# Reordering the second chunk of a fused transformer kernel: the last pair's addition ahead of the middle rows' normalising, weighing steps between the last transposes, output banks swapped

## The chip, the cores and the metric

The kernel runs on the 8 cores of one Trainium2 chip. Each core runs the same program on its own data and exchanges nothing with the others. The metric is the device time of the slowest core in microseconds (us). Five engines work side by side, each on its own queue of instructions, in order: TensorE (PE, matmuls and transposes, results go to PSUM), VectorE (DVE), ScalarE (ACT), GpSimd (POOL), SyncE (SP, which issues the DMAs). They meet through semaphores. PSUM has 8 banks of 128 x 512 floats here, `ps[:, bank, :]`.

## The reference

Input x is 2 x 1024 x 128, all in float32. Four residual blocks follow one another, each on a layer-normalised x:

```
x = x + attn_a(layernorm(x))   # 16 heads of 64, band of +-16 tokens, relative keys, softmax
x = x + ffn(layernorm(x))      # sigmoid(xr @ W_r) * (relu(xk @ W_k)^2 @ W_v)
x = x + attn_b(layernorm(x))   # 16 heads of 8: elu+1 on q and k; rotated scores / plain scores; times v
x = x + ffn(layernorm(x))
```

In the feed-forward block xr and xk mix each token with the one before it. In `attn_b` every row attends to all 1024 rows, so its keys and values are needed for the whole sequence. A core computes the first two blocks and the keys for all 1024 tokens of its batch and the rest for its own quarter of 256.

## The kernel before, in words

The banded attention is worked in two chunks (`c` = 0, 1) of 512 tokens, and in each over 8 pairs of heads (`p` = 0 to 7). Pairs are numbered `n = 8c + p`, so the second chunk has pairs 8 to 15. For one pair:

- `proj` (L653, L657) makes queries and keys on TensorE, `scores` (L674) the banded scores, in bank 5 or 6.
- `add_relative` on VectorE adds the relative scores (L1330, "the addition") and takes the maximum over each row (L1334). GpSimd subtracts it (L451, `sub_max`). ScalarE takes the exponential (L1054, `exp_s`). VectorE sums it and takes the reciprocal (L1339, L1342, `total`), and GpSimd multiplies (L456, `norm`).
- `turn_probs` transposes the probabilities on TensorE (L683, bank 7) and ScalarE copies them to `pt` (L1058, `evac_probs`).

When the pairs of a chunk are through, the values follow. Instead of values per head, the kernel weighs the normalised tokens themselves: `weigh_values(c, v)` (L705) for `v` = 0 to 7, where step v works on token block v % 4 and on pairs 0 to 3 of the chunk for v < 4, on pairs 4 to 7 for v >= 4. Each step fills two banks; one is copied to `arena` by ScalarE (L1068, `evac_even`) and the other by VectorE (L1347, `evac_odd`), and step v waits for the copies of step v-2. `values_out(c, k)` (L715, "output block k" in what follows) multiplies the 16 heads of token block k by the folded value and output weights (16 matmuls, which the profile counts as 32); it needs the copies of step 4+k. Two blocks share one bank and make a half, and `first_sum` (L1363) adds it to x.

The feed-forward block and the first steps of `attn_b` are worked in units of rows: unit 0 has rows 0 to 511, which is the whole of the first chunk, unit 1 rows 512 to 767, unit 2 rows 768 to 1023. Unit 0 lies among the pairs of the second chunk. Its tail there is what the change touches: `stats_mid` and `norm_mid` (L1383) on VectorE normalise x after the feed-forward block ("the middle rows"), `turn_mid` (L764) transposes them and ScalarE copies them (L1111), `project` (L774) makes keys and values of `attn_b`, `add_bias` (L1442, L1444), `exp_neg` (L1116), `elu_one` (L1454) and `value_bias` (L1449) finish them, `turn_keys` (L782) transposes the keys and `keep_keys` (L1121) copies them. GpSimd's `rotation(0)` (L467 to L473) follows `elu_one`, and `first_features(0)` (L480) follows the last weighing step, since it reuses `pt`.

The order on every engine is written out by hand; there is no planner. In the second chunk before the change TensorE's queue behind the scores of pair 15 is: weighing 0, transposes of pair 12, `turn_mid(0)`, transposes of pair 13, weighing 1, transposes of pair 14, weighing 2, `project(0)`, transposes of pair 15, weighing 3, weighing 4, `turn_keys(0)`, weighing 5, output block 0, weighing 6, output block 1, weighing 7, then output blocks 2 and 3 in halves with the feed-forward steps of unit 1 between them. VectorE does `norm_mid(0)` behind the sum of pair 13 (p = 6) and ahead of the addition of pair 15 (p = 7). All transposes of probabilities go through bank 7, so each waits for ScalarE's copy of the one before. Output blocks 0 and 1 of both chunks go to bank 4, blocks 2 and 3 to bank 7. Unit 0 uses banks 3 and 4, the weighing of the second chunk banks 0, 1 and 5, 6.

After the second chunk come the feed-forward steps of units 1 and 2 and their keys, the core's own queries, and 32 steps of denominators, reciprocals and sums over all keys (L912, L1198, L1203, L1549, L951), then the last feed-forward block. SP issues no DMA in the stretch of the change: the last loads ahead of it are those of the second chunk's windows, and the next stores are those of the rotated queries, much later.

## Time and profile before

| what | us |
|---|---|
| median of 3 runs | 237.5 (236.86 to 237.65) |
| profiled execution, device time | 238.88 |
| its span on the slowest core (core 2) | 237.1 |
| spans of the other cores | 232.4 to 234.0 |

The profile is of one execution, on core 2. "PE" is the time in which TensorE has a matmul in flight; "PEld" is its weight load beside it. In the timeline views each line is a run of equal instructions: start, length, engine, line, operation, output <- input, shapes, how many, and in brackets how long the engine had been idle and what it waited for. Lines that are next to each other on TensorE overlap a little, since matmuls are pipelined: the work is best read from start to start.

### The profile page before, as it was taken

How to read it: one execution, taken by the hardware profiler on the slowest of the kernel's cores; microseconds unless marked ns; L12 is line 12 of the kernel's file. 1: busy time of each engine (PE TensorE's matmuls, PEld its weight loads, DVE VectorE, ACT ScalarE, POOL GpSimd, SP SyncE). 2: the span in 40 equal slices, each digit the busy share in tenths (PEclk: the TensorE clock that was granted, in tenths of full speed). 3: DMA queues.
4: the chain of work that ended last, by engine and by line, in shares of the span. 5: the costliest groups of instructions: out<-in, count | busy, mean ns of one | idle time of the engine just before them, and what ended most of it. 6: DMA issues, size and time to landing. Idle time of an engine off the chain costs nothing.

```text
span 237.1 us, 5043 instructions; the slowest of 8 cores (232.4 to 237.1 us)
## 1 busy us (share of the span) xinstructions
PE 217.1 (92%) x2020; PEld 146.5 (62%) x2020; DVE 156.9 (66%) x270; ACT 134.6 (57%) x228; POOL 102.2 (43%) x130
## 2 busy tenths in 40 slices
PE   7998999779999999999699997988999969999994
PEld 2674567656789975767489995753444434444652
DVE  4583568894331168889852356869999887898433
ACT  2315667555720038997651142437999797798212
POOL 5103038897277004556525030074997997020000
PEclk9999999999999999999999999999999999999998
DMA  5938499905899000000000000000050000000000
GB/s 138 273 128 246 96 270 348 171 13 184 176 217 145 3 0 3 0 3 0 4 0 3 0 0 3 1 0 3 22 155 25 1 0 3 0 3 0 3 0 22
DMA packets 12694, 15.77 MB, mean 67 GB/s; under 512 B 864, under 2 KB 9600, under 8 KB 12288
## 3 DMA queue, kind: packets, MB, share of 16 engines
q1 hardware_dynamic: 12672, 15.46, 26.1%
q8 instruction: 16, 0.26, 0.5%
q14 instruction: 6, 0.05, 0.1%
HBM read 12.49 MB, written 2.97 MB: 65 GB/s over the span
## 4 chain that ended last, share of the span: by engine, by line
PE 59%; DVE 16%; ACT 13%; issue 6%; POOL 3%; DMA 2%; SPq 0%; DVEq 0%; ACTq 0%
PE ps L715 12%; PE ps L951 7%; PE ps L657 5%; PE ps L653 5%; PE ps L912 5%; ACT arena L1198 5%; PE ps L705 5%; ACT arena L1203 4%; PE ps L622 3%; PE ps L591 3%; PE ps L674 3%; DVE arena L1549 3%; DVE sm L1330 2%; DMA arena<-in_fold 2%; POOL sm L451 2%
## 5 line engine op out<-in xcount | busy, mean ns | idle before, releaser
L1549 DVE RECIPROCAL arena<-ps 128x257 f32<-128x257 f32 x32 | 54.5, 1754 | 5.7 <-PE ps L912 5.7
L951 PE MATMUL ps<-arena,pt 128*64 128x257 f32 x256 | 34.6, 392 | 1.9 <-DVE arena L1549 1.9
L451 POOL TENSOR_TENSOR sm<-sm,mx 128x512 f32<-128x512 f32 x16 | 16.7, 1045 | 36.3 <-DVE mx L1334 36.0
L715 PE MATMUL ps<-wvo,arena 128*128 128x128 f32 x256 | 30.9, 278 | 0.6 <-issue 0.6
L715 PEld LDWEIGHTS ps<-wvo,arena 128*128 128x128 f32 x256 | 29.4, 192 | 1.5 <-issue 0.8
L1198 ACT ACTIVATE arena<-ps 128x771 f32<-128x771 f32 x32 | 26.0, 813 | 6.9 <-PE ps L912 6.9
L1203 ACT ACTIVATE arena<-arena 128x771 f32<-128x771 f32 x32 | 27.1, 846 | 0.8
L951 PEld LDWEIGHTS ps<-arena,pt 128*64 128x64 f32 x256 | 15.7, 136 | 16.9 <-issue 11.6
L1347 DVE COPY arena<-ps 128x512 f32<-128x512 f32 x16 | 10.9, 684 | 22.1 <-PE ps L705 22.1
L912 PE MATMUL ps<-xw,kbuf 32*128 32x257 f32 x256 | 22.9, 427 | 1.2 <-ACT arena L1198 1.2
L446 POOL TENSOR_TENSOR rm<-rm,mask 128x512 f32<-128x512 f32 x12 | 13.6, 1153 | 21.7 <-DMA rm<-relative 21.7
L480 POOL TENSOR_TENSOR pt<-late 128x512 f32<-128x512 f32 (+2 forms) x24 | 17.8, 776 | 8.3 <-PE ps L705 8.0
L1068 ACT COPY arena<-ps 128x512 f32<-128x512 f32 x16 | 9.4, 586 | 18.1 <-PE ps L705 18.1
L705 PE MATMUL ps<-pt,xw 64*128 64x128 f32 x256 | 17.8, 282 | 0.9 <-DVE arena L1347 0.6
L912 PEld LDWEIGHTS ps<-xw,kbuf 32*128 32x128 f32 x256 | 10.0, 183 | 13.6 <-ACT arena L1198 10.0
L657 PEld LDWEIGHTS ps<-xT,band 128*128 128x128 f32 x64 | 11.7, 190 | 10.6 <-issue 4.5
L653 PE MATMUL ps<-xT,band 128*128 128x512 f32 x32 | 17.5, 628 | 0.8 <-ACT xT L1029 0.8
L657 PE MATMUL ps<-xT,band 128*128 128x272 f32 x64 | 17.7, 399 | 0.1
L705 PEld LDWEIGHTS ps<-pt,xw 64*128 64x128 f32 x256 | 15.4, 187 | 3.2 <-issue 1.5
L1047 ACT COPY kt<-ps 64x544 f32<-64x544 f32 x22 | 13.3, 606 | 2.4 <-PE ps L657 2.1
L1330 DVE TENSOR_TENSOR sm<-ps,rm 128x512 f32<-128x512 f32 x16 | 10.8, 675 | 5.0 <-PE ps L674 3.9
L591 PE MATMUL ps<-mask 128*128 128x512 bf16 x55 | 13.5, 379 | 0.6 <-DVE fbuf L1363 0.6
(192 smaller groups left out, 351.5 us busy)
## 6 DMA issues: line engine op xcount, KB each, us to landing
rm<-relative SPq DMA_DIRECT2D x12, 256.0 KB, 6.7
xw<-normalised SPq DMA_DIRECT2D x4, 512.0 KB, 11.0
relative<-fbuf SPq DMA_DIRECT2D x6, 264.0 KB, 2.2
rest_in<-in_rest SPq DMA_DIRECT2D x1, 1543.5 KB, 16.2
band<-in_band SPq DMA_DIRECT2D x1, 1028.0 KB, 8.8
xw<-rotated SPq DMA_DIRECT2D x8, 128.5 KB, 2.7
rm<-relative SPq DMA_DIRECT2D x8, 128.0 KB, 3.0
arena<-in_value SPq DMA_DIRECT2D x1, 1024.0 KB, 11.2
```

Of the source, the lines that this page charges most:

```text
L451: g.tensor_tensor(sm[:, n % 2], sm[:, n % 2], over_window, ALU.subtract).then_inc(sub_done, 1)
L480: ins_ = g.tensor_tensor(wf[:, quad % 2, r, first:first + n], rk[:, first:first + n, at].unsqueeze(3).broadcast_to([P, n, DB, DB]), v_tok[ ...
L591: t.matmul(ps[:, bank, :], idle[:, 0:P], idle, start=True, stop=True)
L653: t.matmul(ps[:, 0, :], wq[:, p * P:(p + 1) * P], xT[:, HALO + c * CH:HALO + (c + 1) * CH], start=True, stop=True).then_inc(q_ps, 1)
L657: mm = t.matmul(ps[:, 1 + k, 0:KH], wk[:, p * P:(p + 1) * P], xT[:, c * CH + k * KH:c * CH + (k + 1) * KH], start=True, stop=True)
L705: mm = t.matmul(ps[:, STEP_BANKS[c][v % 2] + par, w * P:(w + 1) * P].rearrange("p (g t) -> p g t", t=SUB), xwin[rows, c, win, :], pt[rows, ...
L715: mm = t.matmul(ps[:, Y_BANKS[k // 2], (k % 2) * P:(k % 2 + 1) * P], zh[:, h, k * P:(k + 1) * P], wvo[:, h, :], start=(h == 0), stop=(h == ...
L912: mm = t.matmul(ps[:, bank, 0:NQ], kT[rows, jb * P:(jb + 1) * P], mq[rows, quad, :], start=True, stop=True)
L951: mm = t.matmul(ps[h * D:(h + 1) * D, Z_BANKS[pair], 0:NQ], wf[:, quad % 2, r, jb].rearrange("p a d -> p (a d)"), r_buf[:, jb, r, :], star ...
L1198: a.activation(r_buf[:, jb, 0:ACT_ROWS, :], ps[:, ACT_BANK:ACT_BANK + ACT_ROWS, 0:NQ], ACT.Ln).then_inc(ln_done, 1)
L1203: a.activation(v, v, ACT.Exp, scale=-1.0).then_inc(r_act, 1)
L1549: d.reciprocal(r_buf[:, s % BLK, ACT_ROWS, :], ps[:, DVE_BANKS[s % 2], 0:NQ]).then_inc(r_dve, 1)
```

## The change

- VectorE: `norm_mid(0)` goes from behind the sum of pair 13 to behind the copy of step 3. So the addition of pair 15 comes directly behind the sum of pair 13. The copy of step 1 goes ahead of the sum of pair 15; `add_bias(0)` goes behind the copy of step 5, `elu_one(0)` and `value_bias(0)` behind that of step 6.
- TensorE: behind the scores of pair 15 the queue is now: weighing 0, transposes of pair 12, weighing 1, transposes 13, weighing 2, transposes 14, weighing 3, transposes 15, weighing 4, weighing 5, `turn_mid(0)`, output block 0, `project(0)`, weighing 6, output block 1, `turn_keys(0)`, weighing 7, the wait for the kept keys, output blocks 2 and 3 as before.
- ScalarE: the copy of step 1 goes ahead of the exponential of pair 15; the copy of step 3 ahead of the copy of pair 15; `turned_mid(0)`, `exp_neg(0)` and `keep_keys(0)` go behind the copies of steps 4, 5 and 6.
- Banks: the transposes of pair 14 go to bank 2 and wait for the last key copy instead of pair 13's copy; the transposes of pair 15 wait for pair 13's copy, the last user of bank 7. In the second chunk output blocks 0 and 1 go to bank 7 and blocks 2 and 3 to bank 4.

```diff
-Y_BANKS = (4, 7)
+Y_BANKS = (4, 7, 7, 4)
+TURN_BANKS = {NC * NP_ - 2: 2}
@@ turn_probs
-                need(t, pt_ev, n)
+                if n == NC * NP_ - 1:
+                    t.wait_ge(pt_ev, n - 1)
+                elif n in TURN_BANKS:
+                    t.wait_ge(k_ev, NC * NP_)
+                else:
+                    need(t, pt_ev, n)
@@ TensorE, behind the pairs
                 else:
-                    turn_mid(0)
-                    turn_probs(c, NP_ - 3)
                     t.wait_ge(s_added, NC * NP_)
                 weigh_values(c, 1)
                 if c == 1:
-                    turn_probs(c, NP_ - 2)
+                    turn_probs(c, NP_ - 3)
                 weigh_values(c, 2)
                 if c == 1:
-                    project(0)
+                    turn_probs(c, NP_ - 2)
+                weigh_values(c, 3)
+                if c == 1:
                     turn_probs(c, NP_ - 1)
-                weigh_values(c, 3)
                 t.wait_ge(pt_ev, (c + 1) * NP_)
                 weigh_values(c, 4)
+                weigh_values(c, 5)
+                if c == 1:
+                    turn_mid(0)
+                values_out(c, 0)
+                if c == 1:
+                    project(0)
+                weigh_values(c, 6)
+                values_out(c, 1)
                 if c == 1:
                     turn_keys(0)
-                weigh_values(c, 5)
+                weigh_values(c, 7)
                 if c == 1:
                     t.wait_ge(key_kept, 1)
-                values_out(c, 0)
-                weigh_values(c, 6)
-                values_out(c, 1)
-                weigh_values(c, 7)
@@ ScalarE
                 for p in range(NP_ + 1):
+                    if (c, p) == (1, NP_):
+                        evac_even(c, 1)
                     if p >= 1:
                         exp_s(c, p - 1)
...
-                        if p == NP_:
-                            turned_mid(0)
...
-                    evac_even(c, 1)
                     evac_probs(c, NP_ - 2)
                     evac_even(c, 2)
+                    evac_even(c, 3)
                     evac_probs(c, NP_ - 1)
+                    evac_even(c, 4)
+                    turned_mid(0)
+                    evac_even(c, 5)
                     exp_neg(0)
-                    evac_even(c, 3)
-                    evac_even(c, 4)
+                    evac_even(c, 6)
                     keep_keys(0)
@@ VectorE
                         evac_odd(c, 0)
+                        evac_odd(c, 1)
                     if p >= 1:
                         total(c, p - 1)
...
-                        if p == 6:
-                            norm_mid(0)
...
-                    evac_odd(c, 1)
                     evac_odd(c, 2)
+                    evac_odd(c, 3)
+                    norm_mid(0)
+                    evac_odd(c, 4)
+                    evac_odd(c, 5)
                     add_bias(0)
+                    evac_odd(c, 6)
                     elu_one(0)
                     value_bias(0)
```

## Rows read from the trace of the kernel before

**Rows 1.** The page: TensorE's busy time, and the chain that ended last by engine.
```profile
PE 217.1 (92%) x2020; PEld 146.5 (62%) x2020; DVE 156.9 (66%) x270; ACT 134.6 (57%) x228; POOL 102.2 (43%) x130
...
PE 59%; DVE 16%; ACT 13%; issue 6%; POOL 3%; DMA 2%; SPq 0%; DVEq 0%; ACTq 0%
```

**Rows 2.** Windows, core 2: stretch, length, busy time of each engine, PEclk, DMA.
```profile
112.00:118.00 6.00, 3.69 (x40) 2.83 (x37) 5.43 (x12) 3.65 (x7) 3.26 (x5) 1.00 0.02 4
```

**Rows 3.** Timeline of TensorE, 110 to 136 us (columns as told above).
```profile
110.14 1.08 PE L674 MATMUL ps<-kt,qt 128*32 128x128 f32 x32
...
112.24 0.66 PE L683 MATMUL ps<-ident,pr 128*128 128x128 f32 x4
113.69 0.66 PE L764 MATMUL ps<-ident,fbuf 128*128 128x128 f32 x4 [0.79 <-DVE fbuf L1383]
...
117.39 0.63 PE L683 MATMUL ps<-ident,x 128*128 128x128 f32 x4 [1.52 <-ACT pt L1058]
...
119.04 2.05 PE L774 MATMUL ps<-rest_in,x 128*128 128x128 f32 x16
120.93 0.60 PE L683 MATMUL ps<-ident,pr 128*128 128x128 f32 x4
121.46 2.06 PE L705 MATMUL ps<-pt,xw 64*128 64x128 f32 x32
...
124.75 1.16 PE L705 MATMUL ps<-pt,xw 64*128 64x128 f32 x16 [0.63 <-DVE arena L1347]
125.84 3.84 PE L715 MATMUL ps<-wvo,arena 128*128 128x128 f32 x32
129.61 1.16 PE L705 MATMUL ps<-pt,xw 64*128 64x128 f32 x16
...
135.56 2.05 PE L715 MATMUL ps<-wvo,arena 128*128 128x128 f32 x16
```

**Rows 4.** Timeline of TensorE on core 0, pair 14's transposes.
```profile
115.39 0.63 PE L683 MATMUL ps<-ident,x 128*128 128x128 f32 x4 [1.51 <-ACT pt L1058]
```

**Rows 5.** Timeline of ScalarE, 116 to 126 us.
```profile
116.11 0.67 ACT L1054 ACTIVATE pr<-sm 128x512 f32<-128x512 f32 x1 [2.10 <-POOL sm L451]
116.68 0.57 ACT L1058 COPY pt<-ps 128x512 f32<-128x512 f32 x1
...
125.95 0.59 ACT L1068 COPY arena<-ps 128x512 f32<-128x512 f32 x1 [1.21 <-PE ps L705]
```

**Rows 6.** Timeline of GpSimd, 111 to 116 us.
```profile
111.99 1.05 POOL L456 TENSOR_TENSOR pr<-pr,rtot 128x512 f32<-128x512 f32 x1
115.03 1.04 POOL L451 TENSOR_TENSOR sm<-sm,mx 128x512 f32<-128x512 f32 x1 [2.00 <-DVE mx L1334]
```

**Rows 7.** Timeline of VectorE, 111 to 116 us.
```profile
111.66 1.97 DVE L1383 TENSOR_SCALAR fbuf<-x_tok,mv,rstd 128x128 f32<-128x128 f32 x4
113.56 0.68 DVE L1330 TENSOR_TENSOR sm<-ps,rm 128x512 f32<-128x512 f32 x1
114.27 0.69 DVE L1334 TENSOR_REDUCE mx<-sm 128x8 f32<-128x512 f32 x1
114.87 0.67 DVE L1339 TENSOR_REDUCE tot<-x 128x8 f32<-128x512 f32 x1
115.58 0.20 DVE L1342 RECIPROCAL rtot<-tot 128x8 f32<-128x8 f32 x1
115.70 0.65 DVE L1347 COPY arena<-ps 128x512 f32<-128x512 f32 x1
```

**Rows 8.** The chain of waits in order of time: start, length, what; end of the normalising.
```profile
113.04 0.59 DVE fbuf L1383 x2
```

**Rows 9.** Timeline of VectorE, unit 0's keys, unit 1's normalising, unit 2's addition.
```profile
122.72 0.69 DVE L1454 SCALAR_TENSOR_TENSOR kbuf<-kbuf 128x512 f32<-128x512 f32 x1 [1.32 <-ACT kbuf L1116]
...
136.48 1.12 DVE L1383 TENSOR_SCALAR fbuf<-fbuf,mv,rstd 128x128 f32<-128x128 f32 x2
...
145.05 0.42 DVE L1363 TENSOR_TENSOR fbuf<-ps,x_tok 128x256 f32<-128x256 f32 x1 [0.83 <-PE ps L715]
```

More of the change, by code:

```diff
@@ L680, in turn_probs @@
                 t.wait_ge(norm_done, n + 1)
-                need(t, pt_ev, n)
+                if n == NC * NP_ - 1:
[4 more added lines that the diff above has]
+                    need(t, pt_ev, n)
                 for k in range(CB):
-                    mm = t.transpose(ps[:, 7, k * P:(k + 1) * P], pr_bufs[n % 3][:, k].rearrange("p h w -> p (h w)"), ident[:])
+                    mm = t.transpose(ps[:, TURN_BANKS.get(n, 7), k * P:(k + 1) * P], pr_bufs[n % 3][:, k].rearrange("p h w -> p (h w)"), ident[:])
                 mm.then_inc(pt_ps, 1)
@@ L714, in values_out @@
                 for h in heads:
-                    mm = t.matmul(ps[:, Y_BANKS[k // 2], (k % 2) * P:(k % 2 + 1) * P], zh[:, h, k * P:(k + 1) * P], wvo[:, h, :],
+                    mm = t.matmul(ps[:, Y_BANKS[c * 2 + k // 2], (k % 2) * P:(k % 2 + 1) * P], zh[:, h, k * P:(k + 1) * P], wvo[:, h, :],
                                   start=(h == 0), stop=(h == H - 1))
@@ L1057, in evac_probs @@
                 a.wait_ge(pt_ps, c * NP_ + p + 1)
-                a.copy(pt[:, p, :], ps[:, 7, :]).then_inc(pt_ev, 1)
+                a.copy(pt[:, p, :], ps[:, TURN_BANKS.get(c * NP_ + p, 7), :]).then_inc(pt_ev, 1)
             def evac_value_weights(k):
@@ L1159, in _ @@
                 else:
-                    evac_even(c, 1)
                     evac_probs(c, NP_ - 2)
                     evac_even(c, 2)
+                    evac_even(c, 3)
                     evac_probs(c, NP_ - 1)
+                    evac_even(c, 4)
+                    turned_mid(0)
+                    evac_even(c, 5)
                     exp_neg(0)
-                    evac_even(c, 3)
-                    evac_even(c, 4)
+                    evac_even(c, 6)
                     keep_keys(0)
-                    for v in range(5, NS - 1):
-                        evac_even(c, v)
                     rstd_of(1, f_mv, f_ln, f_rstd)
@@ L1362, in first_sum @@
                     in_chunk = slice(half * 2 % CB, half * 2 % CB + 2)
-                    d.tensor_tensor(x1[:, in_chunk], blocks(ps[:, Y_BANKS[half % 2], 0:2 * P]), x_tok[:, 2 * half:2 * half + 2, :],
+                    d.tensor_tensor(x1[:, in_chunk], blocks(ps[:, Y_BANKS[half], 0:2 * P]), x_tok[:, 2 * half:2 * half + 2, :],
                                     ALU.add).then_inc(x1_done, 1)
@@ L1502, in _ @@
                 else:
-                    evac_odd(c, 1)
                     evac_odd(c, 2)
+                    evac_odd(c, 3)
+                    norm_mid(0)
+                    evac_odd(c, 4)
+                    evac_odd(c, 5)
                     add_bias(0)
+                    evac_odd(c, 6)
                     elu_one(0)
                     value_bias(0)
-                    evac_odd(c, 3)
-                    evac_odd(c, 4)
-                    for v in range(5, NS - 1):
-                        evac_odd(c, v)
                     first_sum(1)
```

## The prediction

> **What bounds the kernel now.** I read the page first: TensorE is busy for 92% of the span and has 59% of the chain that ended last [rows 1]. So in most stages the time moves only if TensorE has less to do or less to wait for. The change gives no engine less to do, so the question is where TensorE stands still in the second chunk. The windows say how much: from 112 to 118 us it is busy for only 3.69 of 6 us, at a granted clock of 1.00 [rows 2]. TensorE's timeline says where. Counted from the transposes that start at 112.24, three gaps stand ahead of the first output sum of rows 512 to 767: 0.79 us ahead of the middle rows' transposes (L764), 1.52 us ahead of pair 14's transposes (L683) and 0.63 us ahead of the weighing at 124.75 (L705), 2.94 us together. From 124.75 on the groups follow one another without a gap [rows 3]. The same gap of 1.5 us stands on core 0 as well [rows 4], so this is no trait of the slowest core.
>
> Next, why. The first gap is a wait for VectorE's normalising of the middle rows (L1383). The second is named after ScalarE's copy of pair 13 at 116.68, which was late because in ScalarE's queue it stands behind the exponential of pair 15 at 116.11 [rows 5]. That exponential waited for GpSimd's subtraction at 115.03 [rows 6], that one for the maximum at 114.27, and that for the addition of pair 15 at 113.56. The addition itself was ready much earlier: its scores are the group that starts at 110.14 and takes 1.08 [rows 3], and VectorE spent 111.66 to 113.56 on the four normalising instructions [rows 7]. So 1.90 us of VectorE's queue is the root of the second gap. The third gap is the weighing waiting for copies that queue behind the key work.
>
> **The change, part by part.** No instruction is added or removed: TensorE's groups, the copies, the four normalising steps and the two output sums stay as many. No DMA is moved, and SP's and GpSimd's queues keep their order. What changes is order, and two or three banks.
>
> *The addition ahead of the normalising (VectorE).* With norm_mid gone from behind total(13), the addition of pair 15 takes its place, at 111.66 instead of 113.56. With the spacings of the rows [rows 7], maximum at 112.37 (+0.71), sum of pair 14 at 112.97 (+0.60), reciprocal at 113.68 (+0.71), copy of step 0 at 113.80 (+0.12), ended 114.45. GpSimd starts the subtraction 0.07 after the maximum's end, 113.13; it is free then, its previous product ending at 113.03 [rows 6]. It ends at 114.17, and the product of pair 14 follows until about 115.2.
>
> *The weighing steps between the transposes (TensorE).* I lay the new queue out with the start-to-start times of the rows [rows 3]: 0.53 for four transposes (120.93 to 121.46), 1.09 for a weighing (124.75 to 125.84), 3.77 for an output block (125.84 to 129.61), 1.89 for the projection (119.04 to 120.93). A copy to TensorE takes 0.14 (the copy ends 117.25, the transposes start 117.39), TensorE to a copy 0.04 (125.91 to 125.95) [rows 3, 5].
> Pair 12's transposes 112.24. Weighing 1 at 112.77 (its added wait, the addition's end 112.34, is over). Pair 13's transposes 113.86. Weighing 2 needs VectorE's copy of step 0, ended 114.45: it starts 114.59, a new wait of 0.20. Pair 14's transposes 115.68, weighing 3 at 116.21, free for pair 15's transposes at 117.30.
> Pair 14 into bank 2 drops its wait for pair 13's copy and takes one for the last key copy, which weighing 0 had already waited for: cost nothing.
>
> *What is late next: pair 15's own chain.* Two copies of step 1 now stand ahead of the exponential (ScalarE) and of its sum (VectorE). ScalarE's starts when weighing 1 ends, 113.93 + 0.04, and ends 114.56, so the exponential starts there and not at 114.19: 0.37 lost. It ends at about 115.2; sum and reciprocal take 0.91 (114.87 to 115.58, + 0.20) [rows 7], so the product runs from 116.2 to 117.24; transposes at 117.38, ended 117.98, ScalarE's copy 118.02 to 118.59 (the copy of step 3, put ahead of it, ends at about 118.0, a tie), and weighing 4 starts at 118.73. TensorE's group was over at 117.98, so 0.75 us is the new wait. If each copy had to queue one more place it would cost 0.59 [rows 5]; if the ties all fall well, nothing less than 0.4 of that wait goes.
>
> *The middle rows and the keys moved behind.* Weighing 4 at 118.73, weighing 5 at 119.82, middle transposes 120.91, output block 0 at 121.44, projection 125.21, weighing 6 at 127.10, output block 1 at 128.19, keys' transposes 131.96, weighing 7 at 132.49, output block 2 at 133.58. In the trace of before the last of these starts at 135.56 [rows 3]. **Sum: 135.56 - 133.58 = 1.98 us earlier.** Cross-check by gaps: 2.94 of old ones against 0.20 + 0.08 + 0.75 = 1.03 of new ones, 1.91 saved; the 0.07 between the two is the overlap of neighbouring groups. I take 2.0.
>
> What hides each moved step: the normalising now runs after the copy of step 3 (118.06), for 1.18 to 1.97 us: four at the pace of the last two of before, or the whole row with the pause that is in it [rows 7, 8]. It is over by 120.0 at the latest, needed at 120.91. Its cost without cover would be up to 1.97. The copy of step 4 behind it ends at 120.7 at the latest, and output block 0 wants it at 121.44. The keys: from the projection's start to the end of elu_one was 119.04 to 123.41, 4.37 us [rows 3, 9]; now 125.21 + 4.37 = 129.6 (its place behind the copy of step 6 gives the same), needed at 131.96, slack 2.3. The kept keys must be copied before output block 2, because that now writes bank 4: transposes end 132.6, copy 133.2, + 0.14 = 133.4 against 133.58. A slack of 0.2 only; if ScalarE has one more copy ahead of it, 0.4 is lost. That is the upper bound of what the bank swap costs; the lower is nothing, and I take nothing, since ScalarE's queue is empty there.
>
> *The SBUF port between VectorE and GpSimd.* The four normalising instructions span 1.97 us, but the last two take 0.59 and start at 113.04, just as GpSimd's product (111.99, 1.05 long) ends [rows 6 to 8]; four at that pace would take 1.18. The Trainium skill ("SBUF — State Buffer", section on who interferes with whom) says that the shared port pair is an exclusive lock and the loser waits for the whole instruction. By that rule (the trace agrees) the normalising costs 1.18 in its new place, where GpSimd is idle; and the keys' rotation, moved to about 129.6 to 133.9, and the features behind it could hold VectorE's first normalising of rows 512 to 767, as at 136.48, where two took 1.12. That is a wait which stood there before too, so the sum would be 1.98 by the rule and 1.98 by the row.
>
> *Behind the output blocks.* From output block 2 on every step of the chain starts from TensorE or from what it released: the normalising at 136.48, 0.92 after block 2's start, and the last addition at 145.05, 9.49 after it [rows 3, 9]. Weighing 7 keeps its place directly ahead of block 2, so this distance stays, and the rest of the kernel shifts as a whole. The profiled execution took 238.88 us, its span 237.1; it becomes 236.9. The three timed runs have a median of 237.5 (1.4 below the profiled one), so the forecast is 237.5 - 2.0 = **235.5 us**.
>
> **The rivals.**
> (B) *All gaps close.* If pair 15's copies meet no queue (step 1's copy short of the exponential, no tie at 118.0), nearly 2.9 us come back: 234.6. For it: the old gaps are that large. Against: the product, transposes and copy of pair 15 are serial and only weighing 3 covers them.
> (C) *Queues cost one more us.* One extra copy on both ScalarE and on the kept keys (0.59 + 0.4): gain 1.0, 236.5. For it: two ties within 0.2 us. Against: the durations repeat within 0.02 in the rows.
> (D) *The addition is not advanced*, that is, the change does not do what it says: it waits also for the scores and for the exponential of two pairs before, and if one of those is late, everything up to weighing 4 is 1.90 late: gain 0.1, 237.4. Against: scores end at about 111.2.
> (E) *Slower: the last pair's chain crosses the copy queues.* The addition frees weighing 1, weighing 1 the two copies, and these now stand ahead of exponential and sum; weighing 4 can't start before the end of that chain, while before it had the projection in front of it as cover. If the addition stays at 113.56 (+1.90) and both ScalarE copies ahead of the exponential and ahead of pair 15's come one place later (+1.2), 3.1 is lost against 2.0 gained: 238.6. It decides from the point where weighing 4 starts after 120.7. For it: the cover of 1.89 is indeed taken away. Against: [rows 7] leave VectorE free at 111.66.
> A fall of TensorE's clock I give no chance of its own: with longer gaps than are left the granted clock was 1.00 [rows 2].
>
> **How the numbers follow.** Forecast 0.62 (its own range 235.0 to 236.1), B 0.10, C 0.12, D 0.09, E 0.07. A change of 0.3%, 0.7 us, is about what a measurement of this kernel can tell from none. Faster by more than that: 0.62 + 0.10 + 0.12 = 0.84; within it: D, 0.09; slower: E, 0.07. The range reaches down to B with a little to spare, 234.5, and up past C, 237.0; D and E, 0.16, are left out.
>
> **What would show it.** In the profile after: the addition of pair 15 (L1330 of before) starts right behind the sum of pair 13 and about 1.9 us ahead of where it was; the gaps of 0.79, 1.52 and 0.63 are gone and one of about 0.75 stands ahead of weighing 4, released by ScalarE's copy of pair 15; the four normalising instructions take about 1.2 instead of 1.97; no wait stands ahead of the keys' transposes or of output block 2; the distance from there to the last addition is 9.49 as before. It is wrong if the gap ahead of weighing 4 is over 1.5, if a wait of the kept keys appears, or if the gain at block 2 is there but not at the end of the span.

## The result, and the profile after

The changed kernel takes 234.05 us (median of 4 runs, 233.71 to 235.20) against 237.18 (4 runs, 236.44 to 237.65): a ratio of 0.985, 95% interval 0.980 to 0.990. Timed again with more runs on one chip it is 0.984 (0.981 to 0.988). The forecast was 235.5 with a range of 234.5 to 237.0: right in sign, too small in size, and the time lies below the range.

The timeline of TensorE in the changed kernel, core 0, from the last scores to the second half of output block 2:

```profile
109.02 1.16 PE L711 MATMUL ps<-pt,xw 64*128 64x128 f32 x16
110.11 0.66 PE L689 MATMUL ps<-ident,pr 128*128 128x128 f32 x4
110.70 1.16 PE L711 MATMUL ps<-pt,xw 64*128 64x128 f32 x16
...
115.22 0.66 PE L689 MATMUL ps<-ident,pr 128*128 128x128 f32 x4
116.55 2.06 PE L711 MATMUL ps<-pt,xw 64*128 64x128 f32 x32 [0.68 <-ACT pt L1067]
118.54 0.66 PE L770 MATMUL ps<-ident,fbuf 128*128 128x128 f32 x4
119.03 3.74 PE L721 MATMUL ps<-wvo,arena 128*128 128x128 f32 x32
122.60 1.95 PE L780 MATMUL ps<-rest_in,x 128*128 128x128 f32 x16
124.48 1.16 PE L711 MATMUL ps<-pt,xw 64*128 64x128 f32 x16
125.58 3.84 PE L721 MATMUL ps<-wvo,arena 128*128 128x128 f32 x32
129.25 0.60 PE L788 MATMUL ps<-ident,kbuf 128*128 128x128 f32 x4
129.78 1.16 PE L711 MATMUL ps<-pt,xw 64*128 64x128 f32 x16
130.87 2.05 PE L721 MATMUL ps<-wvo,arena 128*128 128x128 f32 x16
132.81 0.44 PE L730 MATMUL ps<-ident,fbuf 128*128 128x128 f32 x2
```

The gaps of [rows 3] are gone. One is left, 0.68 us ahead of weighing 4, and its releaser is ScalarE's copy of pair 15 (L1067), as forecast. From pair 12's transposes (110.11) to output block 2 (130.87) it is 20.76 us, where [rows 3] have 135.56 - 112.24 = 23.32. The forecast layout gave 21.34.

VectorE in the same stretch:

```profile
109.41 0.20 DVE L1351 RECIPROCAL rtot<-tot 128x8 f32<-128x8 f32 x1
109.53 0.65 DVE L1339 TENSOR_TENSOR sm<-ps,rm 128x512 f32<-128x512 f32 x1
...
115.95 1.10 DVE L1392 TENSOR_SCALAR fbuf<-x_tok,mv,rstd 128x128 f32<-128x128 f32 x4
...
131.60 1.15 DVE L1392 TENSOR_SCALAR fbuf<-fbuf,mv,rstd 128x128 f32<-128x128 f32 x2
...
140.19 0.42 DVE L1372 TENSOR_TENSOR fbuf<-ps,x_tok 128x256 f32<-128x256 f32 x1 [0.83 <-PE ps L721]
```

The addition of pair 15 (109.53) stands directly behind pair 13's reciprocal, and the four normalising instructions take 1.10 where they took 1.97 beside GpSimd [rows 7]. The last addition comes 9.32 us after output block 2's start, where it was 9.49 [rows 3, 9]. So the whole stretch, from pair 12's transposes to this addition, is 30.08 us against 145.05 - 112.24 = 32.81: **2.73 us shorter**. Laid out from the traces of all eight cores it is 32.80 to 32.83 before and 30.08 to 30.12 after, so it can be read to a few hundredths on any core, which the time of the whole can't.

What lies outside differs from core to core: pair 12's transposes start between 109.0 and 112.2 in the profile before and 109.4 and 110.4 after, and from the last addition to the end it takes 90.6 to 92.3 us in both. The slowest core sets the time. For this reason I read, beside the stretch, the spans and granted clocks of all cores in every execution. Left out are five executions with a whole die at a lower clock, and five of 240.2 to 240.9 us in which only single cores had fallen; with the latter five the last column would be 94 of 712 before, 31 of 88 in e9 and 1 of 88 in e13. Means over executions:

| kernel | executions | median core | slowest core | cores with mean granted clock under 0.995 |
|---|---|---|---|---|
| before | 86 | 234.2 | 236.1 | 88 of 688 |
| changed | 10 | 231.1 | 232.2 | 3 of 80 |
| e2 | 10 | 233.3 | 234.4 | 5 of 80 |
| e3 | 4 | 231.7 | 232.6 | 1 of 32 |
| e4 | 6 | 231.2 | 233.0 | 5 of 48 |
| e6 | 4 | 231.8 | 233.9 | 8 of 32 |
| e8 | 10 | 236.0 | 237.8 | 61 of 80 |
| e9 | 10 | 234.8 | 236.7 | 29 of 80 |
| e10 | 6 | 231.1 | 233.0 | 8 of 48 |
| e13 | 10 | 234.9 | 236.0 | 0 of 80 |
| e14 | 12 | 234.1 | 236.1 | 15 of 96 |
| e15 | 6 | 231.9 | 233.3 | 0 of 48 |
| e16 | 6 | 230.7 | 231.4 | 0 of 48 |
| e17 | 11 | 234.2 | 235.2 | 2 of 88 |
| e18 | 12 | 235.4 | 237.0 | 12 of 96 |

The change brought the median core 3.0 us and the slowest 3.9: two parts, and only the first was in the forecast. Cores that stayed at 0.995 or above have a mean span of 233.97 before and 231.14 changed, 2.83 apart, of which the stretch is 2.73. A core below 0.995 takes 236.5 before, some 2.5 more.

### The profile page after: what moved, and what is told of

The parts are those of the page before. It is cut to its first block, busy times and chain, and to the rows that moved or that the text cites. A ratio compares the mean times of both kernels' runs of the same rounds, so it can differ in the third digit from the quotient of the medians.

```text
span 231.9 us, 5040 instructions; the slowest of 8 cores (230.5 to 231.9 us)
## 1 busy us (share of the span) xinstructions
PE 213.9 (92%) x2017; PEld 145.1 (63%) x2020; DVE 156.1 (67%) x270; ACT 134.7 (58%) x228; POOL 102.2 (44%) x130
## 4 chain that ended last, share of the span: by engine, by line
PE 63%; POOL 10%; DVE 9%; ACT 8%; issue 4%; SPq 3%; DMA 3%; DVEq 0%; POOLq 0%; ACTq 0%
PE ps L721 13%; PE ps L711 7%; PE ps L658 6%; PE ps L654 6%; PE ps L960 5%; PE ps L675 4%; PE ps L921 3%; PE ps L623 3%; PE ps L592 3%; PE ps L689 2%; SPq L415 2%; ACT arena L1207 2%; DMA xw<-rotated 1%; ACT kt L1056 1%; POOL pt L481 1%
## 5 line engine op out<-in xcount | busy, mean ns | idle before, releaser
L468 POOL TENSOR_TENSOR late<-kbuf,rest_in 128x256 f32<-128x256 f32 (+1 forms) x3 | 2.7, 913 | 27.7 <-DVE kbuf L1463 27.7
```

## Experiments

Times are device times; "stretch" is from pair 12's transposes to output block 2 (23.32 before, 20.76 changed), "long stretch" to unit 2's addition (32.81 and 30.08). The counts of cores that an expectation names are those known when it was written.

### Where the 2.73 us come from

**e1, the changed kernel again.** 

> The changed kernel once more, timed in more rounds. In the two profiles the stretch from pair 12's transposes to unit 2's addition on VectorE is 32.81 us before and 30.08 after (median of the cores, none over 0.04 away), so 2.73 us shorter, while the median of the timed runs fell by 3.13. Theory (all of the gain lies in this stretch, the other 0.4 is spread from run to run): the stretch is 30.1 again and the ratio comes out at 234.45/237.18 = 0.988, within 0.002. Rival (something outside the stretch got shorter too): ratio 0.985 or lower, with the tail behind unit 2's addition or the part ahead of pair 12's transposes shorter than before on most cores.


Measured: 233.81 us (6 runs), ratio 0.984 (0.981 to 0.988), long stretch 30.08 on the middle core. Head and tail of the median core are as before within 0.5. Neither text holds fully: nothing else got shorter on the median core beyond 0.3 us, yet the ratio is the rival's. The slowest core gained more than the median one.

**e2, the normalising put back ahead of the addition.**
```diff
@@ VectorE
                         if p == 5:
                             stats_mid(0)
+                        if p == 6:
+                            norm_mid(0)
...
-                    norm_mid(0)
                     evac_odd(c, 4)
```


> The changed kernel with the middle rows' normalising put back between pair 13's sum and pair 15's addition on VectorE; all else as changed. Theory (the addition is the root of the chain): the addition and with it weighing 1, the copy of step 1, the exponential and weighing 4 come 1.5 to 1.9 us later, so the stretch from pair 12's transposes to output block 2 goes from 20.76 to about 22.3, and the time up by 1.5 us against the changed kernel. Rival (the new order on TensorE alone brings the gain, the addition's place is hidden): 20.8 to 21.1, time up by 0.3 at most.


Measured: stretch 22.68, 235.69 us (10 runs), 1.9 over the changed kernel as timed in e1. The rival falls: of the 2.56 us in the stretch 1.92 hang on the addition's place. TensorE's timeline of this kernel, core 1, shows where they stand: the new wait is for the addition itself, ahead of weighing 1.
```profile
111.23 1.16 PE L711 MATMUL ps<-pt,xw 64*128 64x128 f32 x16 [1.39 <-DVE sm L1339]
...
113.44 1.16 PE L711 MATMUL ps<-pt,xw 64*128 64x128 f32 x16 [0.46 <-DVE arena L1356]
```
The second wait, 0.46 ahead of weighing 2, is what the stretch has over the 22.3 that I had laid out.

**e3, the middle transposes between weighings 4 and 5.**
```diff
                 weigh_values(c, 4)
-                weigh_values(c, 5)
                 if c == 1:
                     turn_mid(0)
+                weigh_values(c, 5)
```


> The changed kernel with the middle rows' transposes moved from behind weighing 5 to between weighings 4 and 5. Same work, no new wait: the normalised rows are there in time. Theory (a change between the weighing steps and the other groups costs TensorE about 0.2 us each way, and my sum charged it to weighings that stand next to each other, which don't pay it): the stretch from pair 12's transposes to output block 2 grows by 0.39, from 20.76 to 21.15. Rival (the groups got shorter through the swapped banks or by what runs beside them): it stays at 20.76, within 0.1.


Measured: 21.15, to the hundredth the theory's. Rows of TensorE's timeline, core 0:
```profile
116.45 1.16 PE L711 MATMUL ps<-pt,xw 64*128 64x128 f32 x16 [0.67 <-ACT pt L1067]
117.55 0.66 PE L770 MATMUL ps<-ident,fbuf 128*128 128x128 f32 x4
118.13 1.16 PE L711 MATMUL ps<-pt,xw 64*128 64x128 f32 x16
119.22 3.84 PE L721 MATMUL ps<-wvo,arena 128*128 128x128 f32 x32
122.90 1.95 PE L780 MATMUL ps<-rest_in,x 128*128 128x128 f32 x16
```
Two weighings apart cost 1.10 and 1.09 start to start, side by side 1.99 (116.55 to 118.54 above). Transposes ahead of a weighing take 0.58, ahead of an output block 0.49. An output block behind a weighing takes 3.68 here, behind transposes 3.57. One lone weighing costs 0.39 more than one that has a neighbour. The banks play no part: the second half output block, between the same neighbours in both kernels, takes 1.78 in bank 7 before and 1.79 in bank 4 changed.

**e5, one bank for the transposes.**
```diff
-TURN_BANKS = {NC * NP_ - 2: 2}
+TURN_BANKS = {}
...
-                    t.wait_ge(pt_ev, n - 1)
+                    t.wait_ge(pt_ev, n)
```


> The changed kernel with pair 14's transposes back in bank 7, so that they wait for ScalarE's copy of pair 13 as before, and pair 15's for that of pair 14. Theory: the copy of pair 13 ends at 113.53 where the transposes start at 113.54, so they start 0.1 later, and the stretch from pair 12's transposes to output block 2 becomes 20.9. Rival (the second bank carries the part of the gain that I had not forecast): 21.3 or more.


Measured: 20.88 on the middle core (one run). The second bank is worth 0.12 us.

**e7, the transposes ahead of the weighings.**
```diff
-                weigh_values(c, 1)
                 if c == 1:
                     turn_probs(c, NP_ - 3)
-                weigh_values(c, 2)
+                weigh_values(c, 1)
                 if c == 1:
                     turn_probs(c, NP_ - 2)
-                weigh_values(c, 3)
+                weigh_values(c, 2)
                 if c == 1:
                     turn_probs(c, NP_ - 1)
+                weigh_values(c, 3)
```


> The changed kernel with each of the last three transposes ahead of the weighing step that now precedes it (pair 13, weighing 1, pair 14, weighing 2, pair 15, weighing 3). Theory (pair 15's chain runs over weighing 1, whose copies stand ahead of its exponential and sum): weighing 1 is later by the transposes and by their wait for bank 7, about 1.4 us, and weighing 4 by about 1.8: the stretch from pair 12's transposes to output block 2 becomes 22.5. Rival (only the number of groups ahead of weighing 4 counts): 20.8 to 21.1.


Measured: 23.73 on seven cores and 26.31 on the eighth, whose clock fell; 238.34 us (one run). The theory's side, but 1.2 longer than I had laid out. Core 0 waits 0.77 ahead of pair 14's transposes, 1.67 ahead of pair 15's and 1.17 ahead of weighing 4: pair 15's chain now runs over a weighing that is itself late. Undoing the order of these six groups alone makes the stretch longer than it was before the whole change (23.32).

**e8, the kernel before with its normalising behind the addition, and nothing else.**
```diff
-                        if p == 6:
+                        if p == 7:
                             norm_mid(0)
```


> The kernel before with one edit: the normalising of the middle rows goes behind pair 15's addition and pair 14's sum, TensorE's and ScalarE's order as before. Theory (advancing the addition pays only with the middle transposes moved behind): TensorE now waits for the normalising, which also meets GpSimd's two operations, so the middle transposes come 2.2 later and the stretch from pair 12's transposes to output block 2 goes from 23.33 to about 23.9; time up by 0.5. Rival (the addition alone carries the gain): 21.5 to 22.5, time down by 1 to 2.


Measured: 23.87 to 23.89 on four cores, as laid out; on the four others 25.4 to 26.7. 239.55 us (10 runs), ratio 1.007 (1.002 to 1.012): slower, and by three times what the stretch explains. Timeline of TensorE on core 5:
```profile
110.04 0.66 PE L683 MATMUL ps<-ident,pr 128*128 128x128 f32 x4
113.60 1.11 PE L764 MATMUL ps<-ident,fbuf 128*128 128x128 f32 x4 [2.90 <-DVE fbuf L1383]
114.51 1.06 PE L683 MATMUL ps<-ident,pr 128*128 128x128 f32 x4
```
and the windows of core 2 (stretch, length, busy time of PE, PEld, DVE, ACT, POOL, granted clock, DMA):
```profile
110.00:114.00 4.00, 1.10 (x8) 0.86 (x7) 3.97 (x9) 2.04 (x4) 2.62 (x3) 0.94 0.01 2
114.00:118.00 4.00, 4.00 (x32) 3.31 (x32) 1.37 (x3) 1.90 (x4) 1.04 (x1) 0.63 0.02 4
```
A wait of 2.90 us, and the clock falls to the lower of its two levels, 1.2 GHz, right behind it: four transposes take 1.06 instead of 0.60. It does so on some cores and not on others: core 0 waits 2.92 at the same place and stays at 2.4 GHz. Of the six cores of this profile that are below 0.995, four fell here, one at 70 us and one near 192; over all executions 61 of 80 are below 0.995. This was the first sight of the forecast's second miss.

### Where the rest comes from

**e9, the gaps of the stretch filled in the kernel before.**
```diff
                 else:
+                    t.wait_ge(idle_zeroed, 2)
+                    t.wait_ge(f_gate, 1)
+                    stay_warm(idle_late, 3, 4)
                     turn_mid(0)
...
                 if c == 1:
+                    stay_warm(idle_late, 6, 4)
                     turn_probs(c, NP_ - 2)
```


> The kernel before, with 3 idle matmuls (128x512, of the kind the kernel has) in the gap ahead of the middle rows' transposes and 6 in the gap ahead of pair 14's transposes; they compute nothing that is used and fit into the gaps. What is left open so far: over all runs the median core gained 2.9 us from the change but the slowest core 3.8, and in the kernel before 33 of 224 cores ran at a mean granted clock below 0.995 against 3 of 80 in the changed one. Theory (the gaps of this stretch sometimes bring TensorE's clock down to 1.2 GHz on one of the cores, and the slowest core sets the time): the stretch stays at 23.33 us and the median core at 234.1, but fewer than 5 in 100 cores are below 0.995 and the time falls by 0.8, ratio 0.9965. Rival (the clock falls elsewhere, the share of cores is chance): the share stays near 15 in 100 and the ratio is 1.00 within 0.002.


Measured: stretch 23.33, but 29 of 80 cores below 0.995 and 238.98 us (12 runs), ratio 1.001 (0.997 to 1.004). The theory falls. The rival's words don't hold either (29 of 80 is more than 15 in 100), but its point does: in the profile the fall is elsewhere, near 194 us on core 6. Why 36 in 100 cores fall here, against 13 before, with the stretch as long as before, stays open.

**e11 and e12, the kernel before profiled twice more.** 

> The kernel before once more, for where its granted clock falls. Theory: if a core is below 0.995, its clock is at half for 3.4 us or so in the stretch from 110 to 122 us, and the distance from pair 12's transposes to output block 2 is 1 to 2 us over 23.33 on that core. Rival: the fall lies near 70 or 190 us, as on single cores of the other kernels, and the distance is 23.33 on all cores.

> A second look at the kernel before, for the same question: in which stretch the granted clock falls on the cores that are below 0.995. Theory: between 110 and 122 us. Rival: near 70 or 190 us.


Measured: the stretch is 23.31 to 23.33 on all sixteen cores. One core in each is below 0.995, and in both its clock falls near 193 us, in the last stage. The windows of e12, core 0:
```profile
190.00:192.00 2.00, 0.37 (x8) 0.00 (x0) 2.00 (x2) 1.97 (x4) 2.00 (x3) 1.00 0.00 0
192.00:194.00 2.00, 1.72 (x12) 0.91 (x16) 0.23 (x1) 0.47 (x1) 2.00 (x4) 0.70 0.03 8
194.00:196.00 2.00, 2.00 (x14) 0.96 (x16) 0.94 (x1) 0.95 (x2) 2.00 (x3) 0.50 0.00 0
196.00:198.00 2.00, 2.00 (x22) 0.85 (x18) 1.48 (x2) 1.40 (x2) 1.32 (x2) 0.95 0.00 0
```
and its row in TensorE's timeline:
```profile
192.28 1.52 PE L951 MATMUL ps<-arena,pt 128*64 128x257 f32 x8 [1.91 <-DVE arena L1549]
```
TensorE waits 1.91 us ahead of a sum (L951, 1.09 long elsewhere, 1.52 here) and the clock is down behind it. The releaser named is VectorE's reciprocal, which ended at 192.23; GpSimd's features (L480) ended at 192.02, only 0.2 ahead of it. Over the three profiles of the kernel before, the features are named on 13 of 24 cores. The same wait stands in the changed kernel, core 0, some 2.4 us earlier:
```profile
189.85 1.09 PE L960 MATMUL ps<-arena,pt 128*64 128x257 f32 x8 [1.62 <-POOL pt L481]
```
It is no shorter there: its mean is 1.2 us over those 24 cores (0.3 to 2.2) and 1.3 over 16 cores of the changed kernel (0.7 to 2.2).

**e13, idle matmuls ahead of the ninth sum in the kernel before.**
```diff
                 if s + 2 < STEPS_B:
                     den(s + 2)
+                if s == BLK:
+                    t.wait_ge(key_kept, len(UNITS))
+                    stay_warm(idle_late, 8, OUT_BANK)
                 z(s)
```


> The kernel before with 8 idle matmuls (128x512, used by nothing) ahead of the ninth sum of the last stage, where TensorE waits 0.4 to 2.2 us for GpSimd's features at about 190 us. Theory (this wait lets the clock fall on one core in many executions, and the slowest core sets the time): cores below 0.995 fall from 15 in 100 to 5 or fewer, the slowest core comes to 1.1 us over the median core, the time falls by 1.0, ratio 0.996; the median core stays at 234.2 within 0.2. Rival (the falls are chance of the chip and not tied to this wait): share and ratio as before, 1.000 within 0.002.


Measured: 0 of 80 cores below 0.995, the slowest core 1.2 over the median, and yet 238.04 us, ratio 1.000 (0.997 to 1.003). I had counted the sums wrongly: the wait stands ahead of the seventeenth. At the ninth TensorE had no wait to fill, so the idle matmuls made it late, and the wait ahead of the seventeenth was used up by that: ahead of that sum six of the eight profiled cores wait 0.2 us or less. So this run shortens the same wait from a distance. It cost the median core 0.7 us and gave back the same by the clock.

**e15, the same in the changed kernel.** 

> The changed kernel with the same 8 idle matmuls ahead of the ninth sum. Theory: there are few falls left to remove, so the time is that of the changed kernel, 233.9 within 0.4; where the wait was shorter than the 1.7 us of the idle matmuls they cost up to 0.8 on a core. Rival (the falls left in the changed kernel are at this wait): 0.3 to 0.5 faster.


Measured: 235.13 us, 1.3 over the changed kernel, 0 of 48 cores below 0.995: the cost without the gain.

**e14, the changed kernel's rest moved back by what it had gained.**
```diff
                     value(1)
+                    t.wait_ge(idle_zeroed, 2)
+                    t.wait_ge(x1_done, 3)
+                    stay_warm(idle_late, 13, 7)
                     values_out(c, 3, range(NP_, H))
```


> The changed kernel with 13 idle matmuls (about 2.8 us) ahead of the last half output block, so that everything behind stands where it stood in the kernel before. Theory (where the wait near 190 us falls in time decides whether the clock falls): median core 234.2, share of cores below 0.995 back to about 15 in 100, slowest core 2 us over the median, ratio 1.000. Rival (the place in time doesn't matter): share 4 in 100, slowest core 1.1 over the median, ratio 0.996.


Measured: long stretch 32.88, median core 234.1, slowest 236.1, 15 of 96 cores below 0.995, 238.14 us, ratio 1.001 (0.997 to 1.005). The rival falls: with the changed order and the old place in time, the old share of falls is back. The wait did not only move, though: on three of the eight profiled cores it is 2.4 to 2.8 us long, where none of the 40 above is over 2.2. So place and length aren't told apart by this run. In the profile two cores have one, at the old place; windows of core 4:
```profile
190.00:193.00 3.00, 1.06 (x12) 0.31 (x8) 2.92 (x2) 2.97 (x6) 3.00 (x4) 1.00 0.00 0
193.00:196.00 3.00, 2.57 (x18) 1.39 (x20) 0.22 (x1) 0.42 (x2) 3.00 (x5) 0.74 0.00 0
196.00:200.00 4.00, 4.00 (x34) 1.74 (x30) 3.06 (x2) 2.92 (x4) 2.47 (x3) 0.77 0.00 0
```

**e17, the wait itself filled in the kernel before.**
```diff
+                if s == 2 * BLK:
+                    t.wait_ge(z_ev, 3)
+                    stay_warm(idle_late, 5, Z_BANKS[0])
                 z(s)
```


> The kernel before with 5 idle matmuls (1.1 us) ahead of the seventeenth sum, where TensorE waits 0.4 to 2.2 us for GpSimd's features; they are used by nothing. Theory (this wait lets the clock fall to 1.2 GHz on one core in most executions): 5 or fewer in 100 cores below 0.995 in place of 14, the slowest core 1.1 us over the median core in place of 2.0, the median core 234.2 to 234.6 (on cores with a short wait the matmuls cost up to 0.7), time 237.4, ratio 0.997. Rival (idle matmuls anywhere in the last stage do it by their mere place in time, as in e13): the share falls only if the stage gets later.


Measured: 2 of 88 cores below 0.995, median core 234.2, slowest 235.2, 236.67 us (11 runs), ratio 0.996 (0.992 to 0.999). The rest of the kernel isn't later and the falls are all but gone. So this wait is what lets the clock fall in most executions, and it costs the kernel before some 0.9 us of its slowest core.

**e18, the kernel before shifted by 1.3 us more.** (6 idle matmuls at the place of e14's.)


> The kernel before with 6 idle matmuls (1.3 us) ahead of the last half output block, so that the rest stands 1.3 us later. So far the share of cores below 0.995 is 3 to 4 in 100 with the rest 2.3 to 2.7 us earlier than before, 6 with it 0.8 earlier, 14 at its place and 16 for the changed kernel moved back to it. Theory (place in time decides): the share is again another one, well away from 14, on either side. Rival (a kernel has 14 in 100 as soon as the rest is this late, for another cause such as the time since the start): 14 to 16 again, slowest core 2.0 over the median, time 239.6.


Measured: 238.70 us, 12 of 96 cores, slowest 1.5 over the median. Inconclusive, nearer to the rival: on the late side the share stays at 12 to 16 in 100, on the early side it drops (6 in 100 at 0.8 us earlier, e2; 3 or 4 at 2.3 to 2.7 earlier), and e9 has 36 in 100 at the old place. Place in time alone doesn't order them.

### Can it be bettered?

**e6, weighing 6 beside 4 and 5; e4, that and the middle transposes in the gap ahead of weighing 4; e10, that and the features held back.** Their core:
```diff
@@ TensorE (e4, e10)
                     turn_probs(c, NP_ - 1)
+                    turn_mid(0)
                 t.wait_ge(pt_ev, (c + 1) * NP_)
                 weigh_values(c, 4)
                 weigh_values(c, 5)
+                weigh_values(c, 6)
-                if c == 1:
-                    turn_mid(0)
                 values_out(c, 0)
                 if c == 1:
                     project(0)
-                weigh_values(c, 6)
@@ GpSimd (e10 only)
+            g.wait_ge(f_mixd, 4)
             first_features(0)
```
(e6 leaves the middle transposes ahead of output block 0; the copies of both queues follow TensorE's order)


> The changed kernel with weighing 6 next to weighings 4 and 5, and its copies, the middle rows' copy and the keys' bias moved to match; the middle rows' transposes stay behind the weighings. Theory of switches: two fewer, less 0.1 for a wait of weighing 6 on the copies of step 4: the stretch from pair 12's transposes to output block 2 goes from 20.76 to 20.4 or 20.5. Rival (no price on a switch): 20.76 or, with the wait, 20.9.


Measured: 20.63, 235.71 us. Between the texts: two switches less (0.39), but weighing 6 waits 0.25 for the copies of step 4.


> The changed kernel with two things more: the middle rows' transposes go into the gap ahead of weighing 4 (their normalising ahead of the copy of step 3 on VectorE), and weighing 6 stands next to weighings 4 and 5. Theory of gaps and switches: 0.49 us of transposes into a gap of 0.68, and two switches of 0.2 fewer: the stretch from pair 12's transposes to output block 2 goes from 20.76 to about 19.9, the time 0.9 below the changed kernel, ratio to the kernel before about 0.984. Rival (the stretch is set by the copies, not by TensorE's queue): no less than 20.6.


Measured: stretch 20.33, long stretch 29.96, 234.76 us, which is above the changed kernel. The stretch breaks the rival's bound of 20.6, but gained 0.43 where the theory had 0.86. Behind output block 2 it gave 0.31 back:


> The kernel of the run with the filled gap, with GpSimd's first features held back until VectorE has mixed unit 1's rows. That run gained 0.43 us up to output block 2 and gave 0.31 back behind it, where VectorE's two mixing multiplications took 1.04 instead of 0.62 beside GpSimd's features. Theory (the port between the two engines took it back): the stretch from pair 12's transposes to unit 2's addition goes from 29.96 to 29.65, VectorE's pairs take 0.60 each, the median core is 0.4 below the changed kernel. Rival (the distance is TensorE's own): 29.96.


Measured: long stretch 29.55, 234.85 us. VectorE's two mixing multiplications, core 1 of e4 and then of e10:
```profile
132.06 1.04 DVE L1407 TENSOR_SCALAR fbuf<-fx,mu_rest 128x256 f32<-128x256 f32 x2 [1.39 <-ACT fx L1089]
```
```profile
132.07 0.62 DVE L1408 TENSOR_SCALAR fbuf<-fx,mu_rest 128x256 f32<-128x256 f32 x2 [1.40 <-ACT fx L1090]
```
1.04 us beside GpSimd's features (130.46 to 132.95 on that core) and 0.62 without them (they start at 133.61). The Trainium skill ("SBUF — State Buffer", section on who interferes with whom) describes the pair's shared port as a lock that the loser waits out; the two rows agree.
All three have more slow cores than the changed kernel (21 of 128 below 0.995 against 3 of 80), and where the profile shows the fall it is near 69 us in six of seven cases, in the first chunk, in code that none of them changes (the seventh, core 3 of e6, falls near 191). Why it should be so more often there I could not settle.

**e16, without the neighbouring weighing.** As e10, with `weigh_values(c, 6)` left behind the projection.


> The changed kernel with the middle rows' transposes in the gap ahead of weighing 4 and GpSimd's first features held back until VectorE has mixed unit 1's rows, but weighing 6 left where the change has it. From the runs with and without these: the stretch up to output block 2 goes from 20.76 to 20.4 or 20.5, that up to unit 2's addition from 30.08 to 29.7. Theory (the falls at 69 us are chance): time 0.4 below the changed kernel, 233.5. Rival (any shorter stretch is paid back by the clock elsewhere): no better than 233.9.


Measured: stretch 20.49, long stretch 29.71, 233.18 us (6 runs, 232.85 to 233.60), ratio 0.981 (0.977 to 0.986). It is the fastest of all: 0.4 us less on the median core than the changed kernel, no core below 0.995 in 48, and 0.9 less on the slowest, though none of 48 against 3 of 80 can be chance. TensorE's timeline, core 0:
```profile
115.60 0.66 PE L690 MATMUL ps<-ident,pr 128*128 128x128 f32 x4
116.45 0.66 PE L771 MATMUL ps<-ident,fbuf 128*128 128x128 f32 x4 [0.20 <-DVE fbuf L1392]
117.04 2.06 PE L712 MATMUL ps<-pt,xw 64*128 64x128 f32 x32
```
Of the old gap 0.20 us is left, and the copy of pair 15 is now covered by the middle transposes.

## Why the prediction was wrong, step by step

*The root of the old gaps* (VectorE's normalising ahead of the addition) was right: e2 puts 1.92 of 2.56 us on it.

*The new wait* (0.75 ahead of weighing 4, released by ScalarE's copy of pair 15) was right: 0.68, and weighing 4 starts 6.44 us after pair 12's transposes where I had 6.49. The new wait of 0.20 ahead of weighing 2 came as laid out, but the trace shows no gap for it, only transposes that take 0.66 to the next start.

*The layout behind weighing 4* is the term that was mis-sized. I priced each group by one start-to-start time from [rows 3], whatever stood next to it: 1.09 for a weighing, read from one that is alone between other groups. The same rows have a pair, weighings 3 and 4 from 121.46 on, which takes 2.00 to the next start and not 2.18:

```profile
123.46 0.66 PE L782 MATMUL ps<-ident,kbuf 128*128 128x128 f32 x4
```

In the new order weighings 4 and 5 are neighbours (1.99, not 2.18), output block 0 follows transposes (3.57, not 3.77), the transposes ahead of it take 0.49, not 0.53; output block 1 has transposes behind it instead of a weighing (3.67, not 3.77). 0.19 + 0.20 + 0.04 + 0.10 + 0.05 at weighing 4 = 0.58, which is 21.34 - 20.76. e3 shows the price by itself. My cross-check by gaps gave 1.91, below the layout, and I explained the difference away as overlap. It was too low as well. The trace has 2.94 of gaps before and 0.68 after, 2.26 less, and not 1.91, since the new waits of 0.20 and 0.08 show as no gap. The other 0.30 of the 2.56 is the two output blocks, 3.57 and 3.67 where they took 3.77 and 3.76.

*The distance behind output block 2* "stays": it shrank by 0.17. The keys' transposes now lie between output block 1 and weighing 7, so what VectorE does from output block 1 on has that much more time before block 2: its normalising of unit 1's rows starts 0.73 after block 2 where it was 0.92, and the transposes that wait for it start 1.94 after (132.81 - 130.87), where they were 2.10 after (137.66 - 135.56):

```profile
137.66 0.44 PE L724 MATMUL ps<-ident,fbuf 128*128 128x128 f32 x2
```

I had put this at nothing.

*"A fall of TensorE's clock I give no chance of its own"* is the step that failed outright. I looked for the clock only in the changed stretch, where 1.00 was granted [rows 2], and at one execution. The clock fell elsewhere, on one core or another: near 193 us in the two profiles that caught it, and in 54 of 86 executions of the kernel before the slowest core is below 0.995. The change moved the wait there some 2.7 us ahead, and 4 cores in 100 fall. That is 0.9 us of the slowest core (2.0 over the median core before, 1.1 after). e17 and e13 show that the wait carries it, since the falls go when the wait is filled or used up. That its earlier place is why the changed kernel has fewer falls is borne out by e14 but not shown: there the wait was also longer on some cores, and e9 has more falls at the old place.

*Together:* 1.98 + 0.58 + 0.17 = 2.73 of the stretch, + 0.9 of the slowest core = 3.6, against 3.9 between the means of 86 and 10 executions; of the last 0.3, 0.2 is falls that lengthen the median core too (cores at 0.995 or above gained 2.83, the median core 3.0), and 0.1 lies outside the stretch, where head and tail vary by more than that. The gain of 3.13 in the first comparison is smaller than 3.9 because its four executions of the kernel before have a median of 237.18, where the mean over 85 is 237.9.

*The rivals.* B (234.6) came near the measured 234.05 by luck: the gap it wanted closed is still there. C, D and E didn't come, but e8 shows that E's side was nearer than I had thought. The same edit of VectorE's queue without the new order on TensorE is slower than before, through a wait of 2.9 us and the clock behind it. *The range* was made from queue ties alone. It had no room for a price per group that depends on the neighbour, nor for what the time of eight cores adds to the time of one.

## What to carry to other kernels

A start-to-start time holds for a group between the neighbours it was read with: when a change moves groups, price the switches between 64-row and full-height matmuls apart from the groups (here 0.39 us for a lone weighing). Where the slowest of several cores sets the time, read span and granted clock of all cores over many executions; a stretch that gained 2.7 us on every core was worth 3.9 on the slowest one, mostly because a wait 50 us further on now seldom costs the clock. A fix of one queue can be worth nothing, or less, until the queue that consumes it is reordered too (e8 against e2).

## What the runs showed of the hardware

- A change from 64-row weighings to full-height groups and back costs TensorE 0.39 us; output blocks take 3.57 us between other full-height groups. The PSUM bank makes no difference: the same half between the same neighbours takes 1.78 us in bank 7 and 1.79 in bank 4.
- TensorE's clock went to 1.2 GHz behind waits of 1.8 to 2.9 us on some cores and stayed at 2.4 GHz behind waits as long on others (e12: 1.91 with a fall on core 0, 2.15 without on core 1; e8: 2.90 with a fall on core 5, 2.92 without on core 0).
- Idle matmuls in such a wait keep the clock up on all but 2 of 88 cores, at no cost to the median core (e17); 8 of them ahead of it, at a place without a wait, cost 0.7 us and do the same, because they use the wait up (e13).
